# A decoder layer on eight cores: row maxima by one-hot matmuls, loads in another order, normalising on VectorE, three buffers of stacked operands, and three restack transfers issued by GpSimd

## The chip, the cores and the metric

The kernel runs on the 8 cores of one Trainium2 chip. Each core has 8 of the 64 batch entries, and they do not speak to each other. The time is the device time in microseconds (us) of the slowest core. Before the change it is 208.41 us, the median of 2 runs (208.29 to 208.53).

## The reference

One decoder layer on x of shape (64, 128, 128), that is batch, sequence and model width. Three blocks follow each other, each on a layer norm of its input and added to it:

```python
x = x + self_attention(layernorm(x))      # 16 heads of 8, rotary q and k, linear position bias per head, causal, softmax
x = x + cross_attention(layernorm(x), ctx) # one head of 128, 120 keys, masked where query and key are both past a length
x = x + experts(layernorm(x))              # sigmoid router: 2 of 4 groups, then 4 of 16 experts; silu(x@gate) * (x@up) @ down; plus 2 shared
```

All inputs are float32, and so is the output.

## The kernel before

Each core holds its 8 batch entries at once. They are worked in quarters of two entries up to the stacked operands, by single entries through both attentions, and in halves ("chunks") of four entries through the experts. Each engine runs a list of steps in a fixed order, written as a table of step names and numbers (`TENSOR_ORDER`, `VECTOR_ORDER`, `SCALAR_ORDER`, `POOL_ORDER`; POOL is GpSimd). SP issues the transfers in an order of its own. Engines wait for each other by semaphores only, so a step that waits holds up all that stands behind it in its table.

The steps, with the number of the quarter, entry, score unit or expert behind the dot:

- A0, N1, A1: moments, normalisation and transposition of x for one quarter. AQ, AK, AV: q, k and v with rotation. A3, A4, B3, B4: each of q and k is split into three bfloat16 parts (`split`, in 2 halves), by a copy on ScalarE and a subtraction on VectorE or GpSimd in turn.
- The parts are then stacked. Scores need products of parts of q and k, (0,0), (0,1), (1,0), (1,1), (0,2) and (2,0), and these are laid below each other, so that one matmul of 120 rows sums them all: 64 rows of the causal mask (FL, the fills), 6 groups of 8 rows of parts and a group of the position bias. `stack(h)` (L335) moves the parts of quarter h in six transfers, SP's queue being in order. There are four such buffers, one for each quarter.
- S.i: scores of 4 heads of one entry (4 matmuls into bank pS, L812), and their row maxima on VectorE (L647). There are 32 such units, four for each entry.
- M.b: the 16 maxima of entry b are copied twice side by side (GpSimd, L431), transposed (TensorE, L825), negated and rounded (ScalarE, L504), and the rest is taken (VectorE, L654). `nm` is a tile of 32 rows: 16 heads times two parts. MD.b (L509): ScalarE issues a transfer that lays `nm` into two free rows of the q side of the stack.
- T.i: the scores again, transposed, now less the maximum, since `nm` is one of the rows (L833, bank pT); exponential on ScalarE (L515). V.i: product with v (L847). Since pT is one bank, T of the next unit waits for the exponential of this one.
- U and C1 to C3: sum and division, output projection, first residual x1. N2 and C4 to C7 with P2: second layer norm and cross attention, x2. N3: third layer norm. N2 and N3 are each three operations on GpSimd: addition of epsilon (L384), power -1/2 (L386), normalisation (L389).
- VW.0 and VW.1 (L802): `ctxs` times the cross attention's output weights. MK.0: eight mask tiles `kmask` (L424).
- W: gate and up weights are split in a high and a low part. L3, R, K0 to K3: the split of the chunk's input, the router. E.i, F.i: 36 expert steps (18 for each chunk), E being six matmuls of 512 columns (L917 to L919) and two products on VectorE (L741, L747), F four f32 matmuls (L930), scaling on ScalarE (L571) and the sum on GpSimd (L464).

E.0 waits for the x of all of chunk 0, and the first step T of an entry waits for its maxima:

```python
                if step == "T":
                    if u == 0:
                        pe.wait_ge(s.nm_in[b % 2], 16 * (b // 2 + 1))
```

## Time and profile before

| | |
|---|---|
| median of the runs | 208.41 us |
| the profiled execution's own time | 207.47 us |
| its span on core 3, the slowest | 205.4 us |
| spans of the other cores | 201.9 to 205.3 us |
| busy: TensorE, VectorE, ScalarE, GpSimd | 167.5, 129.3, 123.3, 113.6 us |
| moved by DMA | 10.09 MB, mean 49 GB/s |

The span goes from the first to the last instruction of one core; the execution's own time has what lies around it too. Busy time is a sum over the whole span, and TensorE's 82% is not the same everywhere: it is lower in the attentions than in the experts. In the rows below an engine's name with q (SPq, ACTq) is its queue, which issues transfers; "PEld" is TensorE loading weights; the part in square brackets is idle time of the engine ahead of the row, with what ended it.

### The profile page before, as it was taken

What the parts mean: (1) busy time and instruction counts of PE and PEld (TensorE: products, weight loads), DVE (VectorE), ACT (ScalarE), POOL (GpSimd) and SP (SyncE); (2) the same over time, 40 slices, a digit from 0 to 9 for tenths busy, and PEclk for the clock granted to TensorE, in tenths of its full rate; (3) what the DMA queues carried; (4) which work ended last, traced back from release to release, by engine and by line L of the source; (5) the groups of instructions that cost most, each with busy time, mean ns of one, the idle gap of its engine ahead of it and who ended that gap; (6) DMA issues with size and microseconds to landing.
All of it is one profiled execution on the core that took longest, in us unless ns stands there. A gap on an engine that the chain in (4) does not pass through costs nothing.

```text
span 205.4 us, 3718 instructions; the slowest of 8 cores (201.9 to 205.4 us)
## 1 busy us (share of the span) xinstructions
PE 167.5 (82%) x1239; PEld 132.1 (64%) x1239; DVE 129.3 (63%) x334; ACT 123.3 (60%) x305; POOL 113.6 (55%) x153
## 2 busy tenths in 40 slices
PE   8395658698676959988799998997699699999980
PEld 6164447455454637664578886886588588889870
DVE  1667884459736845577666755675579995756550
ACT  7358853357635746365567686675564358768852
POOL 3424160583575988642325965688843418365664
...
GB/s 51 210 1 114 140 156 181 218 53 89 250 28 73 232 32 3 0 4 4 0 2 5 0 0 0 3 0 2 0 0 3 53 0 0 0 3 2 3 0 51
DMA packets 10594, 10.09 MB, mean 49 GB/s; under 512 B 1904, under 2 KB 9904, under 8 KB 10160
## 3 DMA queue, kind: packets, MB, share of 16 engines
...
## 4 chain that ended last, share of the span: by engine, by line
PE 53%; DMA 16%; DVE 9%; POOL 7%; issue 5%; ACT 4%; SPq 3%; POOLq 1%; DVEq 0%; ACTq 0%
PE pY L930 9%; DMA stacks<-nm 6%; PE pT L833 4%; DMA ctxs<-ctxT_dram 4%; PE pV L930 4%; PE pV L847 3%; DMA stacks<-split 3%; PE pX L752 3%; PE pH L917 3%; DMA xl<-x_dram 3%; PE pU L917 2%; PE pU L919 2%; PE pH L918 2%; PE pU L918 2%; PE pH L919 2%
## 5 line engine op out<-in xcount | busy, mean ns | idle before, releaser
L464 POOL TENSOR_TENSOR xw<-kr,xw 128x512 f32<-128x512 f32 x18 | 23.1, 1284 | 24.2 <-ACT kr L571 23.7
L647 DVE TENSOR_REDUCE mx<-pS 128x4 f32<-128x512 f32 x32 | 22.0, 686 | 16.1 <-PE pS L812 15.8
L464 POOL TENSOR_TENSOR xw<-qr,xw 128x512 f32<-128x512 f32 x18 | 23.1, 1284 | 11.9 <-ACT qr L571 6.3
L930 PEld LDWEIGHTS pY<-w_d,xn1T 128*128 128x128 f32 x216 | 27.5, 191 | 2.8 <-issue 1.0
L515 ACT ACTIVATE PT<-pT 128x512 f32<-128x512 f32 x32 | 19.1, 597 | 16.9 <-PE pT L833 15.2
L930 PE MATMUL pY<-w_d,xn1T 128*128 128x128 f32 x216 | 28.9, 277 | 0.0
L741 DVE SCALAR_TENSOR_TENSOR th<-th,pH 128x512 f32<-128x512 f32 x27 | 18.5, 686 | 15.9 <-ACT th L555 15.7
L555 ACT ACTIVATE th<-pH 128x512 f32<-128x512 f32 x27 | 16.3, 605 | 9.2 <-PE pH L919 9.1
L812 PE MATMUL pS<-stacks 120*128 120x128 bf16 x128 | 16.1, 263 | 6.9 <-DVE mx L647 5.4
L747 DVE SCALAR_TENSOR_TENSOR xn1T<-th,pU 128x512 f32<-128x512 f32 x27 | 18.6, 687 | 1.6 <-PE pY L930 0.7
L384 POOL TENSOR_SCALAR mv<-mv 128x1 f32<-128x1 f32 (+1 forms) x20 | 4.9, 247 | 26.0 <-DVE mv L592 26.0
L833 PE MATMUL pT<-stacks 120*128 120x128 bf16 x128 | 14.8, 248 | 5.3 <-DMA stacks<-nm 3.7
L571 ACT ACTIVATE qr<-pY,comb 128x128 f32<-128x128 f32 x56 | 16.1, 377 | 4.7 <-PE pY L930 4.7
L812 PEld LDWEIGHTS pS<-stacks 120*128 120x128 bf16 x128 | 11.2, 121 | 10.8 <-DVE mx L647 6.6
L833 PEld LDWEIGHTS pT<-stacks 120*128 120x128 bf16 x128 | 9.7, 111 | 10.1 <-DMA stacks<-nm 4.1
...
L847 PE MATMUL pV<-PT,Vs 128*9 128x128 f32 x256 | 13.7, 303 | 1.4 <-ACT PT L515 1.4
L386 POOL TENSOR_TENSOR rstd<-mv,mhalf 128x1 f32<-128x1 f32 (+1 forms) x20 | 13.6, 680 | 1.7
L917 PE MATMUL pH<-x3h,gate_l 128*128 128x512 f32 x27 | 12.8, 475 | 0.1
L571 ACT ACTIVATE kr<-pY,comb 128x128 f32<-128x128 f32 x36 | 10.3, 372 | 4.2 <-PE pY L930 4.2
L571 ACT ACTIVATE kr<-pV,comb 128x128 f32<-128x128 f32 x36 | 10.3, 373 | 2.6 <-PE pV L930 2.6
L930 PE MATMUL pV<-w_d,xn1T 128*128 128x128 f32 x72 | 9.7, 278 | 2.5 <-DVE xn1T L747 2.5
...
## 6 DMA issues: line engine op xcount, KB each, us to landing
...
```

Of the source, the lines that this page charges most:

```text
L464: pool.tensor_tensor(so_far, yw[i % 2], so_far, ALU.add).then_inc(s.acc_ok, 1)
L515: act.activation(PT[:, i % 2, :], pT[:, :], ACT.Exp).then_inc(s.p_ok, 1)
L555: act.activation(th[:, i % 2, :], H_BANK[SECOND[i]][:, :], ACT.Tanh, scale=0.5).then_inc(s.th_ok, 1)
L571: last = act.activation(yw[i % 2][:, q, :], bank[:, q * SEQ:(q + 1) * SEQ], ACT.Copy, scale=comb[:, m, q, e:e + 1])
L647: dve.reduce_max(mx[:, b % 2, u * HU:(u + 1) * HU], pS[:, :].rearrange("p (j k) -> p j k", j=HU), AX.X).then_inc(s.mx_ok, 1)
L741: dve.scalar_tensor_tensor(act_a[:, i % 2, :], th[:, i % 2, :], 1.0, H_BANK[SECOND[i]][:, :], ALU.add, ALU.mult).then_inc(s.a_ok, 1)
L747: dve.scalar_tensor_tensor(gb[:, i % 2, :], act_a[:, i % 2, :], 0.5, U_BANK[SECOND[i]][:, :], ALU.mult, ALU.mult).then_inc(s.g_ok, 1)
L812: last = pe.matmul(pS[:, j * SEQ:(j + 1) * SEQ], Qs[b // QB][0:ROWS, h, seq], Ks[b // QB][0:ROWS, h, seq], start=True, stop=True)
L833: last = pe.matmul(pT[:, j * SEQ:(j + 1) * SEQ], Ks[b // QB][0:ROWS, h, seq], Qs[b // QB][0:ROWS, h, seq], start=True, stop=True)
L847: last = pe.matmul(pV[j * TILE:j * TILE + VC, u * SEQ:(u + 1) * SEQ], Vs[:, b // NB, b % NB, u * HU + j, :], PT[:, i % 2, j * SEQ:(j + 1) ...
L917: pe.matmul(bank, lo[:, e, :], x3h[:, m], start=True, stop=False)
L930: last = pe.matmul(Y_BANK[SECOND[i]][:, q * SEQ:(q + 1) * SEQ], gb[:, i % 2, q * SEQ:(q + 1) * SEQ], w_d[:, e, :], start=True, stop=True)
```

## The change

- *Maxima by one-hot matmuls.* For entries 0 to 3 the transfers MD.0 to MD.3 go. In their place each matmul of T gets one ahead of it into the same columns: `nm` (32 rows) against a column of the 0/1 table `of_head`, repeated 128 times, which adds the two parts of the head's maximum. That makes 4 more bfloat16 matmuls in each of T.0 to T.15. Entries 4 to 7 keep the transfer.
- *Loads in another order.* x of quarter 0 and 1 come earlier on SP, `q_sb` and `k_sb` are loaded in two pieces each, the first of them from ScalarE's queue, and `len_i`, `ctxs` and `late_sb` are issued ahead of `stack(0)`.
- *VectorE normalises.* The last operation of N2 and N3 moves from GpSimd to VectorE. For quarter 0 the addition of epsilon moves to VectorE too.
- *Three stacked operands.* Quarter 3 uses the buffer of quarter 0, whose mask and bias rows stay. Its fills (two on ScalarE, two on VectorE) and its bias transfer go, and SP waits for T.7 ahead of `stack(3)`.
- *Three of quarter 0's six restack transfers*, (1,1), (0,2) and (2,0), are issued by GpSimd (step XK) instead of SP.
- The eight `kmask` tiles become steps of their own, and the tables of all four engines are in another order.

```diff
...
+BUFFERS = 3
+POOL_PAIRS = 3
+BY_CHOICE = 4
+FIRST_Q, FIRST_K = 384, 256
...
 TENSOR_ORDER = steps("""
-    A1.0 AQ.0 AK.0 A1.1 AQ.1 AV.0 A1.2 AK.1 AV.1 AQ.2 AK.2 S.0 A1.3 S.1 S.2 S.3 VW.0 S.4 M.0 S.5 VW.1 S.6 AK.3 S.7 AQ.3 M.1 T.0 S.8 T.1 S.9 V.0 T.2
...
+    A1.0 AK.0 AQ.0 A1.1 AV.0 A1.2 AK.1 AQ.1 AV.1 AK.2 VW.0 AQ.2 A1.3 VW.1 S.0 S.1 AK.3 S.2 S.3 AQ.3 S.4 M.0 AV.2 S.5 T.0 S.6 T.1 S.7 V.0 T.2 S.8 V.1
...
 POOL_ORDER = steps("""
-    MS.0 A0.0 A0.1 A3.0 A0.2 A4.0 A0.3 A3.1 XB.0 XB.1 A3.2 A4.1 M.0 A4.2 M.1 MK.0 M.2 W.0 N2.0 M.3 A3.3 XW.0 W.1 W.2 N2.1 A4.3 C6.0 XW.1 W.3 C6.1 N3.0
...
+    MS.0 A0.0 A0.1 A0.2 A3.0 MK.0 MK.1 MK.2 A4.0 XK.0 MK.3 A0.3 A3.1 XB.0 A4.1 M.0 A3.2 XB.1 MK.4 M.1 XB.2 XB.3 A4.2 M.2 MK.5 W.0 XW.0 N2.0 M.3 A3.3
...
-        stacks = [sb(f"stacks{c}", [128, HEADS, 2, QW], BF16) for c in range(QUARTERS)]
+        stack_sb = [sb(f"stacks{c}", [128, HEADS, 2, QW], BF16) for c in range(BUFFERS)]
+        stacks = [stack_sb[h % BUFFERS] for h in range(QUARTERS)]
...
+        of_head = sb("of_head", [2 * HEADS, HEADS], BF16)
...
-        STACKED = 16 * (1 + len(PAIRS))
+        STACKED = [16 * (len(PAIRS) + int(h < BUFFERS) - POOL_PAIRS * int(h == 0)) for h in range(QUARTERS)]
...
+        def move(engine, h, pair, landed):
...
+            q, k = pair
+            engine.wait_ge((s.q0_ok, s.q1_ok, s.q2_ok)[q], h + 1)
+            engine.wait_ge((s.k0_ok, s.k1_ok, s.k2_ok)[k], h + 1)
+            two = split[:, h % 2, PARTS - 1 - q:PARTS + k + 1:k + q + 1, :]
+            engine.dma_start(stacks[h][group_rows(PAIRS.index(pair))], two).then_inc(landed, 16)
...
             def stack(h):
...
+                if h >= BUFFERS:
+                    sp.wait_ge(s.t_ps, (h - BUFFERS + 1) * QUARTER_UNITS)
+                pairs = PAIRS[:len(PAIRS) - POOL_PAIRS] if h == 0 else PAIRS
+                for pair in pairs:
+                    move(sp, h, pair, s.stack_in[h])
...
+            def load(h):
+                sp.dma_start(xl[:, quarter(h), :], x_c[h]).then_inc(s.x_in[h], 16)
...
+            load(0)
...
+            load(1)
+            sp.dma_start(q_sb[:, FIRST_Q:], q_side[:, FIRST_Q:]).then_inc(s.qb_in, 16)
+            sp.dma_start(k_sb[:, FIRST_K:], k_side[:, FIRST_K:]).then_inc(s.kb_in, 16)
...
+            load(2)
+            load(3)
+            sp.dma_start(len_i[:, :], lens.unsqueeze(0).broadcast_to([128, BATCH])).then_inc(s.c_in, 16)
+            sp.dma_start(ctxs[:, :, :], ctxT.rearrange("b d k -> d b k")).then_inc(s.c_in, 16)
+            sp.dma_start(late_sb[:, :], late).then_inc(s.late_in, 16)
...
+            stack(0)
+            bias(1)
+            sp.dma_start(rows_sb[:, :], rows.unsqueeze(0).broadcast_to([128, rows.shape[0]])).then_inc(s.rows_in, 16)
+            stack(1)
+            bias(2)
+            sp.dma_start(gate_raw[:, :, :], gate).then_inc(s.gate_in, 16)
+            stack(2)
+            sp.dma_start(up_raw[:, :, :], up).then_inc(s.up_in, 16)
+            stack(3)
+            sp.dma_start(w_d[:, :, :], down).then_inc(s.down_in, 16)
...
+            def rstd_of(dst, var, signal, added=False):
...
+                if not added:
+                    sums[0] += 1
+                    pool.tensor_scalar(var, var, EPS, None, ALU.add).then_inc(s.eps_ok, 1)
+                    pool.wait_ge(s.eps_ok, sums[0])
...
-            def normalise(dst, src, mean_var, dev, signal):
-                pool.tensor_scalar(dst, src, mean_var[:, 0:1], dev, ALU.subtract, ALU.mult).then_inc(signal, 1)
...
-                    rstd_of(rstd1[:, g, :], mv1[:, g, :, 1], s.rstd1_ok)
+                    rstd_of(rstd1[:, g, :], mv1[:, g, :, 1], s.rstd1_ok, added=h == 0)
...
+                if step == "XK":
+                    for pair, landed in zip(PAIRS[len(PAIRS) - POOL_PAIRS:], s.pool_stack_in):
+                        move(pool, 0, pair, landed)
+                    pool.wait_ge(s.qa_in, 16)
+                    pool.tensor_tensor(of_head[:, :], idf[0:2 * HEADS, 0:HEADS], idf[0:2 * HEADS, HEADS:2 * HEADS], ALU.add).then_inc(s.of_head_ok, 1)
...
                 if step == "MK":
...
-                    for q in range(BATCH):
-                        last = pool.tensor_scalar(kmask[:, q, :], kpos, len_f[:, q:q + 1], qmask[:, q:q + 1], ALU.is_ge, ALU.mult)
-                    last.then_inc(s.len_ok, 1)
+                    if i == 0:
+                        pool.wait_ge(s.c_in, 32)
+                        pool.wait_ge(s.late_in, 16)
...
+                    pool.tensor_scalar(kmask[:, i, :], kpos, len_f[:, i:i + 1], qmask[:, i:i + 1], ALU.is_ge, ALU.mult).then_inc(s.mk_ok, 1)
...
                 if step == "N2":
...
-                    pool.wait_ge(s.rstd2_ok, i + 1)
-                    normalise(xn2[:, g], x1[:, i, :], mv[:, g], rstd[:, g:g + 1], s.xn2_ok)
...
                 if step == "N3":
...
-                    pool.wait_ge(s.rstd3_ok, i + 1)
-                    normalise(xn3[:, i, :], x2[:, i, :], mv[:, g], rstd[:, g:g + 1], s.xn3_ok)
...
+            act.dma_start(q_sb[:, 0:FIRST_Q], q_side[:, 0:FIRST_Q]).then_inc(s.qa_in, 16)
+            act.dma_start(k_sb[:, 0:FIRST_K], k_side[:, 0:FIRST_K]).then_inc(s.ka_in, 16)
...
-                    act.wait_ge(s.stack_in[h - 2], STACKED)
+                    act.wait_ge(s.stack_in[h - 2], STACKED[h - 2])
+                    if h == 2:
+                        for landed in s.pool_stack_in:
+                            act.wait_ge(landed, 16)
...
-            def moments(src, st, mean_var, signal):
+            def moments(src, st, mean_var, signal, add=False):
...
+                if add:
+                    link(last)
+                    last = dve.tensor_scalar(mean_var[:, :, 1], mean_var[:, :, 1], EPS, None, ALU.add)
...
-                    moments(xl[:, quarter(h)], stats1[:, g], mv1[:, g], s.var1_ok)
+                    moments(xl[:, quarter(h)], stats1[:, g], mv1[:, g], s.var1_ok, add=h == 0)
...
+                    if h == 0:
+                        dve.wait_ge((s.qb_in, s.kb_in)[k], 16)
...
                 if step == "M":
...
-                    if i >= 2:
...
-                        dve.wait_ge(s.nm_in[g], 16 * (i // 2))
+                    if i >= BY_CHOICE + 2:
...
+                        dve.wait_ge(s.nm_in[g], 16 * ((i - BY_CHOICE) // 2))
+                    elif i >= 2:
...
+                        dve.wait_ge(s.t_ps, (i - 1) * UB)
...
+                if step == "N2":
+                    dve.wait_ge(s.rstd2_ok, i + 1)
+                    normalise(xn2[:, one], x1[:, i:i + 1], mv[:, one], rstd[:, one], s.xn2_ok)
+                if step == "N3":
+                    dve.wait_ge(s.rstd3_ok, i + 1)
+                    normalise(xn3[:, i:i + 1], x2[:, i:i + 1], mv[:, one], rstd[:, one], s.xn3_ok)
                 if step == "C5":
...
-                    if i == 0:
-                        dve.wait_ge(s.len_ok, 3)
+                    dve.wait_ge(s.mk_ok, i + 1)
...
                 if step == "A1":
...
-                        pe.wait_ge(s.q_in, 16)
+                        pe.wait_ge(s.qa_in, 16)
...
-                        pe.wait_ge(s.k_in, 16)
+                        pe.wait_ge(s.ka_in, 16)
...
+                    if h == 0:
+                        pe.wait_ge(s.kb_in, 16)
...
                 if step == "S":
...
-                        pe.wait_ge(s.stack_in[i // QUARTER_UNITS], STACKED)
-                        pe.wait_ge(s.filled[i // QUARTER_UNITS], 2 * FILLS)
+                        pe.wait_ge(s.stack_in[i // QUARTER_UNITS], STACKED[i // QUARTER_UNITS])
+                        if i == 0:
+                            for landed in s.pool_stack_in:
+                                pe.wait_ge(landed, 16)
+                        if i // QUARTER_UNITS < BUFFERS:
+                            pe.wait_ge(s.filled[i // QUARTER_UNITS], 2 * FILLS)
...
                 if step == "T":
-                    if u == 0:
-                        pe.wait_ge(s.nm_in[b % 2], 16 * (b // 2 + 1))
+                    if u == 0 and b < BY_CHOICE:
+                        pe.wait_ge(s.nm_ok, b + 1)
+                        if b == 0:
+                            pe.wait_ge(s.of_head_ok, 1)
+                    elif u == 0:
+                        pe.wait_ge(s.nm_in[b % 2], 16 * ((b - BY_CHOICE) // 2 + 1))
...
-                        last = pe.matmul(pT[:, j * SEQ:(j + 1) * SEQ], Ks[b // QB][0:ROWS, h, seq], Qs[b // QB][0:ROWS, h, seq], start=True, stop=True)
+                        cols = pT[:, j * SEQ:(j + 1) * SEQ]
+                        if b < BY_CHOICE:
...
+                            pe.matmul(cols, of_head[:, h:h + 1].broadcast_to([2 * HEADS, SEQ]), nm[:, b % 2, :], start=True, stop=False)
+                        last = pe.matmul(cols, Ks[b // QB][0:ROWS, h, seq], Qs[b // QB][0:ROWS, h, seq], start=b >= BY_CHOICE, stop=True)
...
```

TensorE around T.0, before. pT is the transposed scores, `nm_in0` the transfer of `nm`, pU and pX the products of AQ.3 and the transposition M.1:

```order
L812 MATMUL pS<-stacks 128x128 x3
L785 MATMUL pU<-xn1T,q_sb 128x256 [waits rq_ok,xT_ok]
L786 MATMUL pU<-xn1T,q_sb 128x256
L825 MATMUL pX<-q_sb,mx 32x128 [waits nm_ok,twice_ok]
L833 MATMUL pT<-stacks 128x128 [waits nm_in0]
L833 MATMUL pT<-stacks 128x128 x3
```

And now, the same place:

```order
L852 MATMUL pS<-stacks 128x128 x3
L865 MATMUL pX<-q_sb,mx 32x128 [waits twice_ok]
L828 MATMUL pH<-k_sb,xn1T 128x128 [waits v_ok,xT_ok]
L828 MATMUL pH<-k_sb,xn1T 128x128
L852 MATMUL pS<-stacks 128x128 [waits mx_ok]
L852 MATMUL pS<-stacks 128x128 x3
L880 MATMUL pT<-nm,of_head 128x128 [waits of_head_ok,nm_ok]
L881 MATMUL pT<-stacks 128x128
```

T.0 has moved ahead, to behind M.0 and S.5, and its wait for a transfer is now one for VectorE's result; each of its matmuls has a one-hot one ahead of it.

GpSimd from the first subtraction of quarter 0 on, before (qr is the rest of q, `split` its parts, mv and rstd the moments and the reciprocal deviation of a quarter):

```order
L406 TENSOR_TENSOR qr<-qr,split 128x256 [waits q0_ok]
L384 TENSOR_SCALAR mv<-mv 128x2 [waits xn1_ok,var1_ok]
L386 TENSOR_TENSOR rstd<-mv,mhalf 128x2 [waits eps_ok]
L409 TENSOR_TENSOR split<-qr,split 128x256 [waits q1_ok]
L384 TENSOR_SCALAR mv<-mv 128x2 [waits xn1_ok,var1_ok]
L386 TENSOR_TENSOR rstd<-mv,mhalf 128x2 [waits eps_ok]
```

And now:

```order
L427 TENSOR_TENSOR qr<-qr,split 128x256 [waits q0_ok]
L441 CAST len_f<-len_i 128x8 [waits late_in,c_in]
L443 TENSOR_SCALAR qmask<-len_f,late_sb 128x8 [waits len_ok]
L445 TENSOR_SCALAR kmask<-late_sb,len_f,qmask 128x120 [waits len_ok]
L445 TENSOR_SCALAR kmask<-late_sb,len_f,qmask 128x120 x2
L430 TENSOR_TENSOR split<-qr,split 128x256 [waits q1_ok]
L344 DMA stacks<-split 8x32x256 [waits k1_ok,q1_ok]
L344 DMA stacks<-split 8x32x256 [waits k2_ok,q0_ok]
L344 DMA stacks<-split 8x32x256 [waits k0_ok,q2_ok]
L424 TENSOR_TENSOR of_head<-q_sb 32x16 [waits qa_in]
L445 TENSOR_SCALAR kmask<-late_sb,len_f,qmask 128x120
L403 TENSOR_SCALAR mv<-mv 128x2 [waits xn1_ok,var1_ok]
```

Mask tiles and a wait for the loads of `ctxs` and `late_sb` have come between the two subtractions; three transfers and two more operations have come ahead of the deviation of quarter 3.

## Rows read from the trace of the kernel before

**Rows 1.** The spans of the cores: core, us from first to last instruction, granted TensorE clock.

```profile
core 0: 201.9 us, clock 0.935
...
core 3: 205.4 us, clock 0.901
```

**Rows 2.** The chain that ended last: start us, length us, what.

```profile
21.73 7.76 DMA ctxs<-ctxT_dram
29.53 2.06 PE pX L802 x8
...
33.02 8.04 DMA stacks<-nm
...
52.62 5.25 DMA stacks<-nm
...
66.81 5.71 DMA stacks<-split
...
165.54 0.89 PE pY L930 x8
```

**Rows 3.** Timeline, first 45 us: start us, length us, engine, line, operation [idle before <-releaser].

```profile
8.99 1.85 POOL L386 TENSOR_TENSOR rstd<-mv,mhalf 128x2 f32<-128x2 f32 x1
...
14.87 4.45 SPq L341 DMA_DIRECT2D stacks<-split  x6
...
16.31 0.71 POOL L386 TENSOR_TENSOR rstd<-mv,mhalf 128x2 f32<-128x2 f32 x1
...
23.63 0.40 PE L812 MATMUL pS<-stacks 120*128 120x128 bf16 x4 [0.56 <-DMA stacks<-split]
...
24.68 0.41 PE L752 MATMUL pH<-q_sb,xn 128*128 128x128 f32 x2 [0.65 <-issue]
...
29.21 0.68 DVE L647 TENSOR_REDUCE mx<-pS 128x4 f32<-128x512 f32 x1
...
38.81 0.19 POOL L419 CAST len_f<-len_i 128x8 f32<-128x8 int32 x1
...
39.54 6.07 POOL L424 TENSOR_SCALAR kmask<-late_sb,len_f,qmask 128x120 f32<-128x120 f32 x8
```

**Rows 4.** Timeline of TensorE, 41 to 91.6 us: score steps T (L833) and neighbours.

```profile
41.11 0.40 PE L833 MATMUL pT<-stacks 120*128 120x128 bf16 x4 [1.90 <-DMA stacks<-nm]
...
42.20 0.61 PE L833 MATMUL pT<-stacks 120*128 120x128 bf16 x4 [0.47 <-ACT PT L515]
42.60 0.63 PE L812 MATMUL pS<-stacks 120*128 120x128 bf16 x4
...
52.73 0.39 PE L833 MATMUL pT<-stacks 120*128 120x128 bf16 x4
...
57.91 0.40 PE L833 MATMUL pT<-stacks 120*128 120x128 bf16 x4 [1.80 <-DMA stacks<-nm]
58.15 0.28 PE L752 MATMUL pX<-q_sb,xn 128*128 128x128 f32 x1
...
69.99 0.40 PE L833 MATMUL pT<-stacks 120*128 120x128 bf16 x4
...
72.57 0.40 PE L812 MATMUL pS<-stacks 120*128 120x128 bf16 x4 [0.89 <-DMA stacks<-split]
...
91.34 0.48 PE L917 MATMUL pH<-x3h,gate_l 128*128 128x512 f32 x1
```

**Rows 5.** Busy time of each engine by stretch, and the granted clock (PEclk).

```profile
40.00:50.00 10.00, 7.68 (x80) 5.04 (x80) 6.32 (x11) 5.31 (x11) 7.61 (x10) 0.66 0.29 71
...
80.00:90.00 10.00, 9.01 (x82) 6.30 (x82) 5.48 (x16) 4.99 (x13) 7.56 (x13) 0.70 0.01 3
```

**Rows 6.** Busy time of each engine by stretch, second half.

```profile
163.00:197.00 34.00, 34.00 (x209) 30.01 (x210) 22.20 (x48) 22.91 (x71) 18.07 (x15) 1.00 0.00 1
```

**Rows 7.** Groups of instructions by line and shape, 0 to 91 us.

```profile
L389 POOL TENSOR_SCALAR xn<-x,mv,rstd 128x128 f32<-128x128 f32 x4 | 3.2, 806 | 0.4
...
L597 DVE TENSOR_SCALAR xn<-xl,mv,rstd 128x128 f32<-128x128 f32 x8 | 2.7, 379 | 0.8 <-POOL rstd L386 0.8
```

More of the change, by code:

```diff
@@ L127, in __init__ @@
         self.x_in = [sem(f"x_in{c}") for c in range(QUARTERS)]
-        self.q_in, self.k_in, self.rows_in, self.late_in = (sem(f"{n}_in") for n in ("q", "k", "rows", "late"))
+        self.qa_in, self.qb_in, self.ka_in, self.kb_in = (sem(f"{n}_in") for n in ("qa", "qb", "ka", "kb"))
+        self.rows_in, self.late_in = sem("rows_in"), sem("late_in")
         self.c_in, self.gate_in, self.up_in, self.down_in = sem("c_in"), sem("gate_in"), sem("up_in"), sem("down_in")
@@ L346, in _ @@
-            sp.dma_start(xl[:, quarter(1), :], x_c[1]).then_inc(s.x_in[1], 16)
-            sp.dma_start(k_sb[:, :], k_side).then_inc(s.k_in, 16)
+            load(1)
+            sp.dma_start(q_sb[:, FIRST_Q:], q_side[:, FIRST_Q:]).then_inc(s.qb_in, 16)
+            sp.dma_start(k_sb[:, FIRST_K:], k_side[:, FIRST_K:]).then_inc(s.kb_in, 16)
             bias(0)
-            for h in range(2, QUARTERS):
-                sp.dma_start(xl[:, quarter(h), :], x_c[h]).then_inc(s.x_in[h], 16)
-            for i in range(QUARTERS):
-                stack(i)
-                if i + 1 < QUARTERS:
-                    bias(i + 1)
-                if i == 0:
-                    sp.dma_start(late_sb[:, :], late).then_inc(s.late_in, 16)
-                    sp.dma_start(rows_sb[:, :], rows.unsqueeze(0).broadcast_to([128, rows.shape[0]])).then_inc(s.rows_in, 16)
-                    sp.dma_start(len_i[:, :], lens.unsqueeze(0).broadcast_to([128, BATCH])).then_inc(s.c_in, 16)
-                    sp.dma_start(ctxs[:, :, :], ctxT.rearrange("b d k -> d b k")).then_inc(s.c_in, 16)
-                if i == 1:
-                    sp.dma_start(gate_raw[:, :, :], gate).then_inc(s.gate_in, 16)
-                if i == 2:
-                    sp.dma_start(up_raw[:, :, :], up).then_inc(s.up_in, 16)
-                if i == 3:
-                    sp.dma_start(w_d[:, :, :], down).then_inc(s.down_in, 16)
```

75 lines of the change are left out of this document (31 added, 44 removed).

## The prediction

> **What bounds the kernel now.** I read the spans of the cores first. The slowest core, 3, takes 205.4 us at a mean granted clock of 0.901; the fastest takes 201.9 us at 0.935 [rows 1]. So TensorE's clock explains a little, and core 3's trace is the one to argue from.
>
> Next the chain that ended last. Three transfers stand in it that move no new data, only rows inside SBUF: two of the negated row maxima (`stacks<-nm`), 8.04 and 5.25 us, and one of the split operands (`stacks<-split`), 5.71 us. Ahead of them `ctxs` takes 7.76 us, followed by 2.06 us of products with it [rows 2]. The reader should see that each `nm` transfer carries only 8 KB: it is late because it sits behind large transfers, not because of its size.
>
> The timeline of the front shows what comes before the first maxima. The six restack issues of quarter 0 start at 14.87 us and take 4.45 us, the first score step S.0 starts at 23.63 us, and the fourth maximum is finished at 29.21 + 0.68 = 29.89 us [rows 3]. TensorE's own timeline then gives three marks. T.0 starts at 41.11 us, after 1.90 us of idleness that ends on `stacks<-nm`. T.8 starts at 57.91 us, again released by that transfer; T.7 was at 52.73. T.15 starts at 69.99 us, S.24 waits for `stacks<-split` until 72.57 us, and the first expert E.0 starts at 91.34 us [rows 4]. The clock is low in much of this: 0.66 and 0.70 in 40 to 50 and 80 to 90 us [rows 5], after stretches in which TensorE had waited. From 163 to 197 us TensorE is busy all the time at clock 1.00 [rows 6]. So the experts are bound by TensorE, and what can be won is the start of E.0; the 114 us behind it should move with it.
>
> **The sum, step by step.**
>
> 1. *Start of S.0.* x of quarter 1 is issued third instead of fourth on SP, and one addition on GpSimd goes: about 0.9 us earlier up to the first split parts, an estimate from SP's issues of 4.45/6 = 0.74 us each [rows 3]. But GpSimd now has, between quarter 0's two subtractions, three of the eight `kmask` operations (6.07/8 = 0.76 us each) and what comes ahead of them (39.54 - 38.81 = 0.73): 3.0 us [rows 3]. The first subtraction ends 0.9 earlier than before, near 14.7 by my walk, so that this ends near 17.7 us and the second subtraction, 0.7 us as an estimate from the operations of its size, near 18.4. Then it issues three transfers itself. No row shows a transfer issued by GpSimd. The nearest rows are SP's 0.74 us, and, as upper end, a GpSimd operation drawn out to 1.85 us [rows 3]. I take 1.0 us, nearer SP's, so 21.4. From the end of the last issue of before (14.87 + 4.45 = 19.32) to S.0 (23.63) are 4.3 us, so the stack lands near 25.7. Queued behind the issues on GpSimd are another `kmask`, the reciprocal deviation of quarter 3 (about 1 us) and so VectorE's normalisation and A1.3, which now stands ahead of S.0 on TensorE. I expect A1.3 at 24.1 us, against 24.68 before [rows 3], and behind it VW.1, 2.06 us [rows 2]. Both roads give S.0 at about **26.5 us, 2.9 later than before**. With 0.74 us an issue it is 25.7; with 1.85 it is 29.
> 2. *S.0 to T.0.* Before, S.0 to the fourth maximum took 29.89 - 23.63 = 6.3 us, and 3.1 more passed to the issue of `nm` at 33.02 [rows 2, 3]. Now both `VW` steps lie ahead of S.0, VectorE has less left to do between, though two products of quarter 3 still come between the scores. I take 5.3 + 2.2 = 7.5 us; bounds 6.3 and 9.4. T.0 needs no transfer any more, only `nm` itself, so T.0 starts at **34.0 us, 7.1 earlier**. This is where the 8.04 us go: 0.9 of them to the later S.0 and the shorter way from it.
> 3. *T.0 to T.15.* The wait ahead of T.8 goes. T.7 to T.8 was 57.91 - 52.73 = 5.2 us where the other steps take (52.73 - 41.11)/7 = 1.66 [rows 4]: **-3.5**. The 64 one-hot matmuls come in. Four bf16 matmuls of a step take 58.15 - 57.91 = 0.24 us, 0.06 each, at full clock, and 42.60 - 42.20 = 0.40, 0.10 each, at half [rows 4]. They lie on the path, as one bank of PSUM makes product, exponential and next product a chain. 64 x 0.06 = **+3.8**; at half clock 6.4; at the price of an f32 matmul (0.89/4 = 0.22 [rows 2]) 14.2. I take the first: they are bf16, with 32 rows in place of 120. T.0 to T.15 took 69.99 - 41.11 = 28.9, so T.15 is at 34.0 + 28.9 - 3.5 + 3.8 = **63.2, 6.8 earlier**.
> 4. *T.15 to E.0.* Quarter 3 reuses the buffer of quarter 0, and SP waits for T.7. T.7 falls near 34.0 + 7 x 1.9 = 47 us, while the last part of quarter 3 is split behind T.10, near 54; so that wait costs nothing, and the stack lands 5.7 us after its last issue [rows 2], near 60, ahead of S.24. The wait of 0.9 us at S.24 [rows 4] goes: **-0.9**. If quarter 3 came as late as before, S.24 would stand at 72.6 again. Normalising moves from GpSimd, 0.81 us, to VectorE, 0.38 us or less [rows 7]: 0.4 to 0.5 on each of four links of the chain C3 to C4 and C7 to L3: **-2.0**. VectorE gets 8 x 0.38 us at most in this half and loses two mask fills; ScalarE loses two. Against it S.22, S.23 and T.21 now lie between T.15 and E.0: **+1.5**. E.0 starts 6.8 + 0.9 + 2.0 - 1.5 = **8.2 us earlier, near 83.1**.
> 5. *Behind E.0.* The same four links for batches 4 to 7, of which the chain has about half where TensorE has idle time: **-1.0**. The rest is TensorE's work, which is the same. Bounds 0 and -3.
> 6. Splitting the loads of `q_sb` and `k_sb`, loading `ctxs` early (idle queues, as the restack transfers start only at 14.87 us [rows 3]), and spreading `kmask`: nothing beyond step 1. The cover of the early loads is the time before the first split part; were it gone, their excess would push S.0.
>
> The span falls by 9.2, to 196.2 us. The profiled execution's own time is 207.47 us, 2.1 above its span, and the median of the runs is 208.41, 0.9 above that. With both kept, the forecast is **199.2 us**.
>
> **The rivals.**
>
> A. *The forecast*: 199.2 us, 193 to 203 by its own bounds. Chance 0.55.
>
> B. *More comes back than the waits.* Where TensorE waits less, the clock may be granted higher: in 40 to 50 and 80 to 90 us it was busy 7.68 and 9.01 us at 0.66 and 0.70 [rows 5]. At full clock that work would be some 5 us shorter. For it: the clock fell after the waits. Against it: much of it is bound by other engines. 199.2 - 5 = 194 us. Chance 0.15.
>
> C. *GpSimd becomes the bound in front.* One of its operations took 1.85 us beside a copy on VectorE, where its like took 0.71 [rows 3]. VectorE has copies and normalisations exactly where GpSimd is to issue three transfers. At 1.85 us each S.0 is 2.6 us later: 201.8 us. The Trainium skill (SBUF — State Buffer, "SBUF: two separate sides") says that GpSimd cannot write descriptors while VectorE holds the port pair that they share, which speaks against issuing from GpSimd. The pair of rows agrees with it in kind. Its figure for one such transfer, 3.1 us in place of 0.62, would make an estimate of 3 x 2.1 = 6 us, and 205.5 us. Chance 0.12.
>
> D. *The old wait in a new place.* The stack of quarter 3 comes no earlier than before, because split parts, SP's queue and the wait on T.7 hold it up; then S.24 stands at 72.6 us and only parts of steps 4 and 5 are left. The mending of the links (2.0) and about 0.5 behind E.0 make 206 us. For it: SP's issues are in order. Against it: every input of it is 6 us earlier. Chance 0.13, a third of it for milder forms, at 203 to 204.
>
> E. *Slower.* The one-hot matmuls cost far more than their like. One mechanism: their weights are one column read 128 times, and they alternate with matmuls of another height. At the f32 price of 0.22 us the gain is gone (199.2 - 3.8 + 14.2 = 209.6). Slower by over 2% needs 0.06 + 13.4/64 = 0.27 us each; at half clock the f32 price is 0.44, and the time near 220 us. Chance 0.05.
>
> **The numbers.** The likeliest case gives 199.2. The range is 193 to 205: B below, C and the milder part of D above; left out are the late end of D, E, and a gain beyond B, under 2 in 10. A difference of 2% (4.2 us) is about what a measurement of this kernel tells from none: under 204.2 is faster. A and B, 0.10 of C and 0.03 of D make 0.83; 0.02 of C, 0.10 of D and 0.01 of E make 0.13; slower 0.04.
>
> **What will show it.** In the trace after: S.0 near 26.5 us with A1.3 and VW.1 right ahead of it (step 1); T.0 near 34, with no `stacks<-nm` before T.16 (step 2); steps T.0 to T.15 near 1.9 us apart, T.7 to T.8 no longer than the rest (3); S.24 not released by a transfer, E.0 near 83 (4); from E.0 to the end 113 us (5). The forecast is wrong if GpSimd's issues take over 1.9 us each, if a step T holds TensorE much over 0.5 us at full clock, or if E.0 starts earlier but the experts then wait, for `w_d` or for routing.

## The result, and the profile after

The changed kernel is **slower**: 224.36 us, median of 11 runs (222.82 to 226.17), against 208.71 us, median of 10 runs of the kernel before (208.29 to 210.64). The ratio is 1.073, with an interval of 1.069 to 1.077. The forecast was 199.2 us with a range of 193 to 205: it missed by 25 us, on the other side. The slowest core of the profiled execution, core 2, has a span of 222.7 us at a mean granted clock of 0.824, against 205.4 us at 0.901 before [rows 1]. In some executions the cores of one die are granted a lower clock than the others and the time is a per cent or more longer; medians and ranges here are over all executions, ratios over those without it.

TensorE's timeline on that core shows where it went. The columns are those of [rows 4]; L880 is the one-hot matmul, L881 the stack matmul of the same head, L965 the first expert.

```profile
38.53 0.23 PE L880 MATMUL pT<-nm,of_head 32*128 32x128 bf16 x1
38.69 0.23 PE L881 MATMUL pT<-stacks 120*128 120x128 bf16 x1
38.85 0.23 PE L880 MATMUL pT<-nm,of_head 32*128 32x128 bf16 x1
...
42.88 0.28 PE L880 MATMUL pT<-nm,of_head 32*128 32x128 bf16 x1
43.09 0.29 PE L881 MATMUL pT<-stacks 120*128 120x128 bf16 x1
43.31 0.28 PE L880 MATMUL pT<-nm,of_head 32*128 32x128 bf16 x1
...
86.59 0.28 PE L880 MATMUL pT<-nm,of_head 32*128 32x128 bf16 x1
...
88.10 0.29 PE L881 MATMUL pT<-stacks 120*128 120x128 bf16 x1
...
110.31 0.48 PE L965 MATMUL pH<-x3h,gate_l 128*128 128x512 f32 x1
```

Read the distance between starts, not the length, since each matmul runs into the next. At full clock (granted clock 1.00 from 38.5 to 39.8 us) one of these begins every 0.16 us, at half clock (0.50 from 42.9 to 44.4 us) every 0.217 us. Before, the distances were 0.06 and 0.10 us [rows 4]. So not only the 64 new matmuls are dear: the 64 stack matmuls between them became as dear. From the start of T.0 (38.53) to that of T.15 (86.59) pass 48.1 us, where 29.2 were forecast; the last matmul of T.15 starts at 88.10. Also of note: no wait is recorded between these matmuls, so neither the chain of waits nor the busy shares point at them.

The busy times by stretch (columns as in [rows 5]: PE, PEld, DVE, ACT, POOL, granted clock, DMA share, GB/s) show what follows from it.

```profile
40.00:50.00 10.00, 9.53 (x69) 4.47 (x67) 4.29 (x8) 2.88 (x6) 2.37 (x4) 0.59 0.50 141
50.00:60.00 10.00, 10.00 (x69) 4.89 (x69) 4.38 (x10) 3.61 (x7) 2.71 (x3) 0.50 0.13 54
...
80.00:90.00 10.00, 10.00 (x68) 5.42 (x67) 4.28 (x11) 4.27 (x8) 5.49 (x8) 0.50 0.45 146
```

TensorE counts as busy for 10.00 of 10 us, and no other engine for more than 5.5 of them. Yet it starts only 68 to 72 matmuls in each ten, and the granted clock is 0.50, which is 1.2 of 2.4 GHz, in every stretch from 50 to 90 us.

The timeline of GpSimd and TensorE in the front, which step 1 of the prediction speaks of (L786 is A1.3, L852 S.0):

```profile
15.30 0.67 POOL L427 TENSOR_TENSOR qr<-qr,split 128x256 f32<-128x256 f32 x1 [2.38 <-ACT split L485]
...
16.96 3.18 POOL L445 TENSOR_SCALAR kmask<-late_sb,len_f,qmask 128x120 f32<-128x120 f32 x3
20.11 0.67 POOL L430 TENSOR_TENSOR split<-qr,split 128x256 bf16<-128x256 f32 x1
20.72 2.92 POOL L344 DMA_DIRECT2D stacks<-split  x3
...
24.93 0.72 POOL L405 TENSOR_TENSOR rstd<-mv,mhalf 128x2 f32<-128x2 f32 x1
...
27.20 0.66 PE L786 MATMUL pH<-q_sb,xn 128*128 128x128 f32 x2 [4.90 <-DVE xn L621]
...
29.36 0.63 PE L852 MATMUL pS<-stacks 120*128 120x128 bf16 x4
```

The three transfers issued by GpSimd take 2.92/3 = 0.97 us each. S.0 starts at 29.36 us on this core; the median of the eight cores is 27.5 us.

### The profile page after: what moved, and what is told of

Its sections match the earlier page's. It is cut to its first block, busy times and chain, and to the rows that moved or that the text cites. A ratio compares the mean times of both kernels' runs of the same rounds, so it can differ in the third digit from the quotient of the medians.

```text
span 222.7 us, 3854 instructions; the slowest of 8 cores (218.8 to 222.7 us)
## 1 busy us (share of the span) xinstructions
PE 193.8 (87%) x1303; PEld 141.7 (64%) x1303; DVE 137.7 (62%) x349; ACT 119.2 (54%) x303; POOL 103.4 (46%) x140
## 4 chain that ended last, share of the span: by engine, by line
PE 64%; DVE 15%; POOL 6%; issue 5%; ACT 4%; DMA 3%; POOLq 1%; SPq 0%; DVEq 0%; ACTq 0%
PE pT L881 7%; PE pY L978 7%; PE pT L880 6%; PE pV L895 6%; PE pS L852 5%; PE pX L786 5%; PE pV L978 4%; DMA xl<-x_dram 3%; DVE th L775 3%; DVE xn1T L781 2%; PE pH L965 2%; PE pH L967 2%; PE pH L966 2%; PE pU L967 2%; PE pU L966 2%
## 5 line engine op out<-in xcount | busy, mean ns | idle before, releaser
L673 DVE TENSOR_REDUCE mx<-pS 128x4 f32<-128x512 f32 x32 | 22.0, 689 | 25.6 <-PE pS L852 25.4
L536 ACT ACTIVATE PT<-pT 128x512 f32<-128x512 f32 x32 | 19.1, 598 | 29.2 <-PE pT L881 28.3
L881 PE MATMUL pT<-stacks 120*128 120x128 bf16 x128 | 24.5, 254 | 0.0
L852 PE MATMUL pS<-stacks 120*128 120x128 bf16 x128 | 18.0, 287 | 2.1 <-DVE mx L673 2.1
L880 PE MATMUL pT<-nm,of_head 32*128 32x128 bf16 x64 | 17.6, 275 | 0.5 <-ACT PT L536 0.5
L895 PE MATMUL pV<-PT,Vs 128*9 128x128 f32 x256 | 16.2, 346 | 2.0 <-DVE nm L683 1.3
L881 PEld LDWEIGHTS pT<-stacks 120*128 120x128 bf16 x128 | 11.1, 102 | 8.6 <-issue 1.1
L852 PEld LDWEIGHTS pS<-stacks 120*128 120x128 bf16 x128 | 12.6, 130 | 5.9 <-DVE mx L673 3.0
L405 POOL TENSOR_TENSOR rstd<-mv,mhalf 128x1 f32<-128x1 f32 (+1 forms) x20 | 12.5, 623 | 5.4 <-DVE mv L616 3.8
L451 POOL COPY mx<-mx 128x16 f32<-128x16 f32 x8 | 2.0, 256 | 27.3 <-DVE mx L673 27.3
L978 PE MATMUL pV<-w_d,xn1T 128*128 128x128 f32 x72 | 10.7, 295 | 2.6 <-DVE xn1T L781 2.4
L965 PE MATMUL pH<-x3h,gate_l 128*128 128x512 f32 x27 | 12.5, 462 | 0.5 <-DVE th L775 0.4
L403 POOL TENSOR_SCALAR mv<-mv 128x1 f32<-128x1 f32 (+1 forms) x19 | 4.4, 232 | 18.0 <-DVE mv L613 18.0
```

What stands on the lines that cost most here:

```text
L536: act.activation(PT[:, i % 2, :], pT[:, :], ACT.Exp).then_inc(s.p_ok, 1)
L673: dve.reduce_max(mx[:, b % 2, u * HU:(u + 1) * HU], pS[:, :].rearrange("p (j k) -> p j k", j=HU), AX.X).then_inc(s.mx_ok, 1)
L852: last = pe.matmul(pS[:, j * SEQ:(j + 1) * SEQ], Qs[b // QB][0:ROWS, h, seq], Ks[b // QB][0:ROWS, h, seq], start=True, stop=True)
L880: pe.matmul(cols, of_head[:, h:h + 1].broadcast_to([2 * HEADS, SEQ]), nm[:, b % 2, :], start=True, stop=False)
L881: last = pe.matmul(cols, Ks[b // QB][0:ROWS, h, seq], Qs[b // QB][0:ROWS, h, seq], start=b >= BY_CHOICE, stop=True)
L895: last = pe.matmul(pV[j * TILE:j * TILE + VC, u * SEQ:(u + 1) * SEQ], Vs[:, b // NB, b % NB, u * HU + j, :], PT[:, i % 2, j * SEQ:(j + 1) ...
```

## The experiments

Three theories were set against each other for the price of 0.16 us: **A**, a matmul that uses another number of rows than the one ahead can't run into it; **B**, weights read 128 times from one column are slow; **C**, adding to columns that were just written waits for the write. All ratios below are to the kernel before, timed beside each experiment, with their 95% intervals. Its median there lay between 207.40 and 208.36 us, so ratios are what is compared.

**Experiment 1: the same one-hot matmuls with 128 rows.** The work is the same; 96 rows of zeros are added.

```diff
-        nm = sb("nm", [2 * HEADS, 2, SEQ], BF16)
-        of_head = sb("of_head", [2 * HEADS, HEADS], BF16)
+        nm = sb("nm", [128, 2, SEQ], BF16)          # rows 32 to 127 cleared once
+        of_head = sb("of_head", [128, HEADS], BF16)  # rows 32 to 127 are zero
...
-  pe.matmul(cols, of_head[:, h:h + 1].broadcast_to([2 * HEADS, SEQ]), nm[:, b % 2, :], start=True, stop=False)
+  pe.matmul(cols, of_head[:, h:h + 1].broadcast_to([128, SEQ]), nm[:, b % 2, :], start=True, stop=False)
```

> The changed kernel, but the one-hot table and nm have 128 rows, the added 96 being zero, so that a one-hot matmul and the matmul behind it have nearly the same height (128 and 120 rows instead of 32 and 120). In the changed kernel's trace each of the eight matmuls of a step T takes 0.216 us at half clock (42.88 to 43.09) and 0.16 at full, against 0.10 and 0.06 for the four of a step before: 64 x 2 x 0.115 = 15 us on TensorE. Theory A (a matmul of another height than the one ahead of it can't run into it, both pay): the step falls to 8 x 0.10 = 0.8 us or less, time 224.4 - 15 = 209 or, with the clock back, 200. Theory B (weights read from one repeated column are slow): no change, 224. Theory C (a matmul that adds to the columns just written waits for them): no change, 224.

Measured: **199.82 us**, ratio 0.960 (0.954 to 0.966). TensorE's timeline of core 7, the slowest:

```profile
36.57 0.31 PE L885 MATMUL pT<-nm,of_head 128*128 128x128 bf16 x1
36.67 0.31 PE L886 MATMUL pT<-stacks 120*128 120x128 bf16 x1
...
38.31 0.23 PE L885 MATMUL pT<-nm,of_head 128*128 128x128 bf16 x1 [0.33 <-ACT PT L541]
38.38 0.22 PE L886 MATMUL pT<-stacks 120*128 120x128 bf16 x1
38.44 0.22 PE L885 MATMUL pT<-nm,of_head 128*128 128x128 bf16 x1
...
62.14 0.22 PE L885 MATMUL pT<-nm,of_head 128*128 128x128 bf16 x1
...
85.53 0.77 PE L970 MATMUL pH<-x3h,gate_l 128*128 128x512 f32 x1
```

and its busy times by stretch:

```profile
40.00:50.00 10.00, 8.53 (x136) 5.79 (x134) 9.09 (x18) 6.74 (x14) 5.08 (x7) 1.00 0.61 174
50.00:60.00 10.00, 8.89 (x124) 6.69 (x123) 8.39 (x22) 7.52 (x20) 6.48 (x12) 1.00 0.21 55
```

The distances are 0.06 and 0.10 us again, 136 matmuls start in ten microseconds instead of 69, and the clock is 1.00. Four times the rows cost nothing that can be seen, and without the mix of heights the loss is gone: the kernel is faster than the one before. C falls with this run, since it adds to just-written columns in the same way.

**Experiment 2: four one-hot matmuls, then four stack matmuls.** The row counts stay 32 and 120, but they change twice in a step instead of eight times.

```diff
+  if b < BY_CHOICE:
+      for j in range(HU):
+          pe.matmul(pT[:, j * SEQ:(j + 1) * SEQ], of_head[...], nm[...], start=j == 0, stop=False)
   for j in range(HU):
-      if b < BY_CHOICE:
-          pe.matmul(cols, of_head[...], nm[...], start=True, stop=False)
       last = pe.matmul(cols, Ks..., Qs..., start=b >= BY_CHOICE, stop=...)
```

> The changed kernel, but a step T does its four one-hot matmuls first and then the four of the stack, so that the height changes twice in a step instead of eight times, and no matmul adds to the columns that the one ahead of it wrote. Theory A: a step of 8 x 0.10 + 2 x 0.115 = 1.03 us at half clock instead of 1.73, 16 x 0.7 = 11 us less: 213, less still with a higher clock. Theory B (repeated column): the one-hots keep their price, the stack's four are back at 0.10: 1.3 us, 217. Theory C (adding to fresh columns): 0.8 us, 209 or less.

Measured: 203.89 us (201.77 to 207.07), ratio 0.974 (0.962 to 0.986). Its timeline:

```profile
51.27 0.40 PE L852 MATMUL pS<-stacks 120*128 120x128 bf16 x4 [0.95 <-DVE mx L673]
51.60 0.39 PE L878 MATMUL pT<-nm,of_head 32*128 32x128 bf16 x4
51.93 0.40 PE L882 MATMUL pT<-stacks 120*128 120x128 bf16 x4
```

Four matmuls of 120 rows and the change behind them take 0.33 us, and so do four one-hot matmuls and the change back: about 3 x 0.06 + 0.16 each. Within a group the distance is 0.06 us although the one column is still read 128 times, which theory B doesn't allow. The time by itself would fit C's expectation (209 or less) as well; it is the rows and experiment 1 that speak for A. Each change costs 0.10 us. Two changes in each of 16 steps make 3.2 us; the ratio is 0.014 above that of experiment 1, which is 3.0 us of 208.4, with intervals wide enough for anything up to 6 us.

**Experiment 3: one-hot weights laid out in full**, so that no column is read twice (`of_wide`, 32 x 16 x 128, written by ScalarE ahead of T.0, for which GpSimd makes `of_head` earlier); 32 rows as in the changed kernel.

```diff
-  pe.matmul(cols, of_head[:, h:h + 1].broadcast_to([2 * HEADS, SEQ]), nm[:, b % 2, :], start=True, stop=False)
+  pe.matmul(cols, of_wide[:, h, :], nm[:, b % 2, :], start=True, stop=False)
```

> The changed kernel, but the one-hot weights are laid out in full, 32 rows x 16 heads x 128 columns (a copy on ScalarE near 7 us, where it is idle), so that nothing is read with a repeated column. Theories A and C: no change, 0.216 us a matmul at half clock, 224. Theory B: one-hots at 0.10 us, and 209 to 217.

Measured: 223.75 us, ratio 1.073 (1.064 to 1.083), just like the changed kernel. The distance at half clock is unchanged, in its timeline:

```profile
37.87 0.28 PE L885 MATMUL pT<-nm,of_wide 32*128 32x128 bf16 x1
38.08 0.29 PE L886 MATMUL pT<-stacks 120*128 120x128 bf16 x1
```

B falls.

**Experiment 4: the rest of the change without the one-hot matmuls.** The maxima go by transfer again, as before, with four stacked operands; the new orders, loads, GpSimd's three transfers and VectorE's normalising stay.

```diff
-BUFFERS = 3
+BUFFERS = 4
...
-BY_CHOICE = 4
+BY_CHOICE = 0     # MD.0 to MD.3, the fills and the bias of quarter 3 are back
```

> The changed kernel without one-hots and with four buffers of stacked operands: MD.0 to MD.3 are issued by ScalarE again, the fills and the bias transfer of quarter 3 are back. What is left of the change are the loads' order, normalising on VectorE, the issues by GpSimd and the tables. If the one-hot matmuls are the whole loss, these others keep what the forecast gave them outside of steps 2 and 3: 204 to 208. If the new order of work loses by itself (S.0 stood at 29.36 us instead of 23.63), 209 to 214.

Measured: 210.39 us (207.05 to 212.48), ratio 1.003 (0.998 to 1.009). By the ratio that is 209.0 us, above the first expectation and at the lower edge of the second. All the rest of the change together brings nothing that can be measured while the transfers of the maxima stand in the way.

**Experiments 5 and 11: 64 and 96 rows.** These ask which row counts mix freely with 120.

```diff
-  of_head[:, h:h + 1].broadcast_to([2 * HEADS, SEQ])
+  of_head[:, h:h + 1].broadcast_to([64, SEQ])     # experiment 5; 96 in experiment 11
```

> The changed kernel with 64 rows in the one-hot matmuls (32 of them zeros) beside the 120 rows of the stack matmuls. Theory A1, what costs is a change between row counts that use a different part of the array (up to 32, up to 64, more than 64 rows), whatever the two are: still 0.16 us a matmul at full clock and 0.22 at half, clock 0.50 from 50 to 90 us, 221 to 226 us. Theory A2, only matmuls of up to 32 rows are slow beside full ones: 0.06 and 0.10 us a matmul as with 128 rows, 199 to 202 us. In between (205 to 215 us) neither holds as it stands.

> The changed kernel with 96 rows in the one-hot matmuls (64 of them zeros). Theory A1, row counts above 64 use the whole array and mix freely with 120: 0.06 us a matmul at full clock, 199 to 201 us as with 128 rows. Rival: the engine must be set anew whenever the number of 32-row groups changes, so that 96 rows beside 120 drain it as 64 did: 221 to 225 us.

Measured: 64 rows 222.88 us, ratio 1.076 (1.065 to 1.088); 96 rows 197.27 us, ratio 0.950 (0.945 to 0.956). The timeline with 64 rows

```profile
36.75 0.23 PE L883 MATMUL pT<-nm,of_head 64*128 64x128 bf16 x1
36.91 0.23 PE L884 MATMUL pT<-stacks 120*128 120x128 bf16 x1
```

and with 96

```profile
39.03 0.23 PE L885 MATMUL pT<-nm,of_head 96*128 96x128 bf16 x1
39.09 0.22 PE L886 MATMUL pT<-stacks 120*128 120x128 bf16 x1
```

show 0.16 and 0.06 us. The rival of experiment 11 (221 to 225 us) is out. So it isn't the height as such: 96 or 128 rows beside 120 run at full pace, 32 or 64 beside 120 don't. Theory A, as it was worded first (any other height), is too wide; what holds is that a change between kinds of matmul costs 0.10 us, and that 96, 120 and 128 rows are of one kind. The Trainium skill (TensorEngine Tiling (Array Packing), "Key Properties") has the rule: changing the tiling mode drains TensorE. By the same page of the Trainium skill ("Available Configurations") the row tilings are of 128, 64 and 32 rows. The four row counts agree with it, if a matmul of 32 or 64 rows is taken to be in the smaller mode. That is an inference here: the rows show when the price is paid, not the mode.

The granted clock follows the same line. From 50 to 60 us it is 0.50 in all eight cores of the changed kernel and of experiments 3, 5 and 12, and 1.00 in all eight cores of experiments 1, 2, 6 and 11 (6 and 12 follow below).

**Experiments 6 and 12: the one-hot matmuls alone on the kernel before**, with 128 rows and with 32. Orders, loads, four stacked operands and normalising on GpSimd stay as before.

```diff
+BY_CHOICE = 4
...
-    MS.0 A0.0 A0.1 A3.0 A0.2 A4.0 A0.3 ...
+    MS.0 A0.0 A0.1 A3.0 A0.2 A4.0 XK.0 A0.3 ...    # XK: of_head; MD.0 to MD.3 leave ScalarE's order
...
+  if b < BY_CHOICE:
+      pe.matmul(cols, of_head[...], nm[:, b % 2, :], start=True, stop=False)
```

> The kernel before with one part of the change alone: the maxima of entries 0 to 3 added by one-hot matmuls of 128 rows (96 of them zeros) instead of four transfers; orders, loads, buffers and normalising stay. Theory P, the one-hot matmuls carry nearly all of the gain of 8.6 us that the 128-row form has: the version without them was at 210.4 us, so they are worth 10.6 us there; alone they give 198 to 201 us. Theory Q, the gain needs the new orders, since here S.0 to S.7 and their maxima stand ahead of T.0: T.0 only 2 to 3 us earlier than 41.1, the wait ahead of T.8 gone (3.5 us), 202 to 205 us.

> The kernel before with the one-hot matmuls of 32 rows alone, all else as before: what the 128-row form of it did in 202.2 us. Theory, the changes of row count are the whole loss and cost the same in either order of work: 202.2 + (224.4 - 199.8) = 226.8, so 222 to 229 us. Rival: part of those 24.6 us belongs to the new orders: 208 to 220 us.

Measured: 128 rows 202.21 us, ratio 0.977 (0.968 to 0.986); 32 rows 226.54 us, ratio 1.092 (1.081 to 1.102). The difference, 24.3 us, is that of the changed kernel and experiment 1 (224.4 - 199.8 = 24.6). So the price is a property of this one edit and not of the new orders. With 128 rows the time is that of theory Q: the old order keeps T.0 behind S.7, at 39.42 us (before 41.11; 2 to 3 us were expected), and from there to T.15 at 64.87 pass 25.5 us, 3.4 less than before, as the wait ahead of T.8 is gone.

**Experiment 7: normalising on GpSimd again**, on top of experiment 1.

```diff
   if step == "N2":
       ...
+      pool.wait_ge(s.rstd2_ok, i + 1)
+      pool.tensor_scalar(xn2[:, g], x1[:, i, :], mv[:, g][:, 0:1], rstd[:, g:g + 1], ALU.subtract, ALU.mult).then_inc(s.xn2_ok, 1)
+  # N3 likewise with xn3; N2 and N3 leave VectorE's order
```

> The 128-row form with xn2 and xn3 normalised on GpSimd again, each behind its reciprocal deviation as before the change. By the prediction's steps 4 and 5 the move to VectorE is worth 2.0 + 1.0 us: 202.8 us, with E.0 2 us later than 85.5. Rival: VectorE is busy 7 to 9 of 10 us between 40 and 90 us now, so that what the chain wins the scores lose: 199 to 200.5 us.

Measured: 197.75 us, ratio 0.954 (0.944 to 0.963), no worse than with VectorE, and perhaps better, below both expectations. E.0 did not come 2 us later but 2.0 us earlier (median of the eight cores 82.0 us, against 84.0 in experiment 1). The groups of instructions by line and shape show the prices. In experiment 1, on VectorE:

```profile
L626 DVE TENSOR_SCALAR xn<-x,mv,rstd 128x128 f32<-128x128 f32 x8 | 7.5, 962 | 0.0
L626 DVE TENSOR_SCALAR x<-xw,mv,rstd 128x128 f32<-128x128 f32 x8 | 5.2, 658 | 0.1
```

In experiment 7, on GpSimd:

```profile
L465 POOL TENSOR_SCALAR xn<-x,mv,rstd 128x128 f32<-128x128 f32 x8 | 6.4, 806 | 0.8
L478 POOL TENSOR_SCALAR x<-xw,mv,rstd 128x128 f32<-128x128 f32 x8 | 6.4, 803 | 0.8
```

On VectorE one of them takes 0.31 us at best but 0.96 and 0.66 us on average, and up to 1.82 us; on GpSimd all take 0.80 to 0.81. Why VectorE's are drawn out no run here separates.

**Experiment 8: all six restack transfers of quarter 0 issued by SP**, on top of experiment 1.

```diff
-POOL_PAIRS = 3
+POOL_PAIRS = 0
```

> The 128-row form with all six restack transfers of quarter 0 issued by SP, none by GpSimd. By step 1 of the prediction the road over GpSimd's three issues (2.9 us) sets S.0: without them S.0 is limited by SP's own queue, the split parts being ready when they are, and comes 1 to 2 us earlier than 27.4, the whole near 198.5 us. Rival: six issues of 0.74 us one after another on SP take as long as three and three, S.0 no earlier than 27.4 or up to 1.5 us later, 199.5 to 201.5 us.

Measured: **194.83 us**, ratio 0.9405 (0.933 to 0.948), apart from experiment 1 (0.954 to 0.966). It is also better than either expectation had it. GpSimd's timeline in experiment 1

```profile
17.83 1.00 POOL L344 DMA_DIRECT2D stacks<-split  x1
19.07 1.82 POOL L344 DMA_DIRECT2D stacks<-split  x2 [0.24 <-issue]
...
22.95 0.72 POOL L405 TENSOR_TENSOR rstd<-mv,mhalf 128x2 f32<-128x2 f32 x1
```

TensorE's there

```profile
25.22 0.66 PE L791 MATMUL pH<-q_sb,xn 128*128 128x128 f32 x2 [3.52 <-DVE xn L626]
...
27.38 0.63 PE L857 MATMUL pS<-stacks 120*128 120x128 bf16 x4
```

and the timeline of SP, GpSimd and TensorE in experiment 8

```profile
14.31 6.30 SPq L344 DMA_DIRECT2D stacks<-split  x6
...
20.75 0.77 POOL L405 TENSOR_TENSOR rstd<-mv,mhalf 128x2 f32<-128x2 f32 x1
...
23.71 0.41 PE L791 MATMUL pH<-q_sb,xn 128*128 128x128 f32 x2 [1.51 <-DVE xn L626]
...
24.82 0.39 PE L857 MATMUL pS<-stacks 120*128 120x128 bf16 x4
```

show two roads. SP's six issues end at 14.31 + 6.30 = 20.61 us, no later than GpSimd's at 19.07 + 1.82 = 20.89. And the reciprocal deviation of quarter 3, queued behind the issues, comes 2.2 us earlier when they are gone; A1.3, which stands ahead of S.0 on TensorE, hangs on it, and comes 1.5 us earlier (23.71 against 25.22). The rest is the clock: VW.1 and what stands with A1.3 take 24.82 - 23.71 = 1.1 us at a granted clock of 1.00, behind 1.51 us of idleness, and 27.38 - 25.22 = 2.2 us at 0.50 in experiment 1, behind 3.52. The median start of S.0 over the eight cores is 24.3 us, against 27.5 in experiment 1 (and 27.5 in the changed kernel).

**Experiments 9 and 10: both edits, and then the mask tiles later.** Experiment 10 also moves four mask tiles on GpSimd:

```diff
-    MS.0 A0.0 A0.1 A0.2 A3.0 MK.0 MK.1 MK.2 A4.0 XK.0 MK.3 A0.3 ...
+    MS.0 A0.0 A0.1 A0.2 A3.0 A4.0 XK.0 A0.3 MK.0 MK.1 MK.2 MK.3 ...
```

> The 128-row form with both edits that paid when undone alone: all six restack transfers of quarter 0 issued by SP, and xn2 and xn3 normalised on GpSimd again. If the two act in different places (the start of S.0, and the chain between T.15 and E.0), their ratios to the kernel before multiply: undoing the normalising moved the ratio from 0.960 to 0.954, SP's issues from 0.960 to 0.9405, so 0.935, near 194 us. Rival: both free GpSimd in the same stretch and only one counts: 0.94 and no less.

> The kernel of the run ahead of it with four mask tiles, three of which stand between quarter 0's two subtractions on GpSimd, moved behind both subtractions and behind the reciprocal deviation of quarter 3. By step 1 of the prediction they hold the second subtraction up by 2.3 us and what stands with them (0.19 + 0.63) by 0.8 more, and with it the last split part and S.0: S.0 2.5 to 3 us earlier than without the edit, ratio lower by 0.010 to 0.014, near 191.5 us. Rival: SP's six issues one after another, or x of quarter 1 and VectorE's products, set S.0 by then, and it gains under 1 us.

Measured: 195.54 us, ratio 0.940 (0.933 to 0.947), and 194.97 us, ratio 0.936 (0.928 to 0.944). Experiment 9 decides nothing: its ratio is the rival's 0.94, but the interval has the theory's 0.935 in it too. The median E.0 over the cores is 77.6 us there, 3.0 earlier than in experiment 8 (80.6), yet the time, which is that of the slowest core, doesn't show it. The expectation of experiment 10 missed: the median S.0 moves from 24.2 to 23.7 us only, as its rival said. Experiments 8, 9 and 10 can't be told apart by their times; any of them is about 6% faster than the kernel before and 12% faster than the changed one, and experiment 8 needs the fewest edits: 96 rows of zeros, and one number.

## Why the prediction was wrong, step by step

The table holds the prediction's marks against core 2 of the changed kernel and core 7 of experiment 1, both the slowest of their executions (us).

| | forecast | changed kernel | experiment 1 |
|---|---|---|---|
| S.0 | 26.5 | 29.36 | 27.38 |
| T.0 | 34.0 | 38.53 | 36.57 |
| T.0 to T.15 | 29.2 | 48.1 | 25.6 |
| E.0 | 83.1 | 110.31 | 85.53 |
| E.0 to the end | 113 | 112.4 | 112.3 |

**Step 3 failed, and its term of +3.8 us is the step that decided the sign.** The price of 0.06 us was read off four matmuls of one kind standing together [rows 4]. The prediction took "they are bf16, with 32 rows in place of 120" as a reason for the low price, and that was the cause of the high one. From T.0 to the last matmul of T.15 (88.10; 62.55 in experiment 1) the changed kernel needs 23.6 us more than experiment 1. Sixteen matmuls at 0.16 and 112 at 0.217 us make 26.9 us; in experiment 1, eight at 0.106 and 120 at 0.06 make 8.0. Of those 18.9 us, 128 x 0.10 = 12.8 are the changes themselves; the other 6.1, and the 4.7 left over (23.6 - 18.9) of other work, are put down to the half clock. That split is worked out, not measured by itself. The prediction's own sign came too: "if a step T holds TensorE much over 0.5 us at full clock"; T.0 holds it for 8 x 0.16 = 1.3 us. With the one kind of matmul the price of 0.06 us was right, and the step takes 25.6 us, 3.6 less than forecast.

**Rival E named the place and half of the mechanism**, "they alternate with matmuls of another height". It was given 0.05. It also set the right mark: slower by over 2% needed 0.27 us for each one-hot matmul. The surcharge falls on its neighbour too, so that at half clock a one-hot matmul adds 2 x 0.217 - 0.106 = 0.33 us. Its other half, one column read 128 times, is wrong (experiment 3). The rule of the Trainium skill on draining, told above, spoke against this change, and the prediction didn't weigh it.

**Step 1** put S.0 at 26.5 us; the median core has 27.5, core 2 29.36. The issue price was right, 0.97 us against 1.0, and so was the gain from the earlier load: VectorE's first use of x of quarter 1 is at 6.8 us, before at 7.7, as the median of eight cores. Only core 2 had no gain from it (8.06 us), and that is much of why it is late: its first subtraction ends at 15.97 us, where 14.7 were forecast, and between the two subtractions it needs 4.1 us, where 3.0 were. The term that was too small in both kernels is the one from GpSimd's last issue to A1.3: 24.1 - 21.4 = 2.7 us in the forecast, 27.20 - 23.64 = 3.6 here and 25.22 - 20.89 = 4.3 in experiment 1. Taking the issues off GpSimd gave 3.2 us at S.0 (experiment 8), the largest gain of any repair behind the first. **Rival C** thus had the place right, GpSimd in front, but not the price: it had 1.85 us an issue. The Trainium skill (SBUF — State Buffer, "SBUF: two separate sides") has 3.1 us in place of 0.62 for a transfer from GpSimd beside a copy on VectorE. A surcharge of that size the trace doesn't show: the three issues took GpSimd 2.9 to 3.3 us together on every core of both kernels, on core 2 with a copy of 1.14 us on VectorE beside them (at 22.10 us).

**Step 2** gave 7.5 us from S.0 to T.0. It takes 9.2 in both kernels, inside its bounds, where the granted clock is 0.58 and 0.62 from 30 to 40 us and the products of quarter 3 lie between the scores. The direction was right: with no `stacks<-nm` in between, T.0 is 2.6 us earlier than before in the changed kernel and 4.5 in experiment 1.

**Step 4** named -2.0 for normalising on VectorE, from a row of 0.38 us [rows 7]. The operations of that row all lie in the first 20 us. In the places that normalising was moved to it took 0.96 and 0.66 us, on average as much as on GpSimd. From T.15 to E.0 passed 23.4 us in experiment 1 (62.14 to 85.53) and 20.6 in experiment 7 (62.14 to 82.73), where 19.9 were forecast. This term failed too: it was to bring 2.0 us, and taking it back brought E.0 forward by 2.0 (medians of the cores, experiment 7). The stack of quarter 3 was indeed no wait any more.

**Step 5** and the rest behind E.0 hold: 112.4 us, 113 forecast. **Rivals B and D** didn't come: the clock gave nothing back in the changed kernel, and no old wait took a new place. In experiment 1 B's mechanism is there: from 40 to 50 us TensorE has clock 1.00, before 0.66 [rows 5].

By the terms of the sum, against its span of 196.2 us: S.0 +2.9, S.0 to T.0 +1.7, T.0 to T.15 +18.9, T.15 to E.0 +3.8, behind -0.7, together 26.6, and 222.7 is 26.5 more. Seven tenths of the miss is step 3, and that is one unit price with the clock that came along with it.

That experiment 1, with this price mended, stands at 199.8 us beside a forecast of 199.2 is in part luck. Against its span of 197.8 us the terms are off by +0.9, +1.7, -3.6, +3.5 and -0.8, and the one large gain covers the losses of steps 1, 2 and 4.
